# Two-layer graph network on 103,125 edges: the last group of edges loaded as two halves, and TensorE's last iteration written out

**Profile.** How to read it: one execution, slowest core, us unless ns; L and a number is a source line. 1 busy time by engine, 2 the same in 40 slices (tenths; PEclk the granted TensorE clock), 3 DMA queues, 4 the chain that set the end, 5 groups by cost and what they waited for, 6 DMA issues and landing times. The chain is left out here.

```text
span 2126.3 us, 42196 instructions
## 1 busy us (share of the span) xinstructions
PE 1717.5 (81%) x10678; PEld 1558.9 (73%) x10679; DVE 1000.5 (47%) x4060; ACT 430.4 (20%) x861; POOL 1541.2 (72%) x1630
## 2 busy tenths in 40 slices
PE   5888788888888888888837878878878878888886
PEld 2787788888878878888736767767767767777775
DVE  5666666666667667667622222222222222232232
ACT  3322322222232232232201111111111111111110
POOL 5677777777777777777547777777777777777773
PEclk9995655555555555555557767767776667777776
DMA  3222222222222222222122222222222222222221
GB/s 74 40 42 44 42 41 43 42 43 42 44 41 43 44 41 43 42 43 43 27 35 44 44 43 46 44 44 45 45 43 45 43 45 45 43 45 45 43 45 19
DMA packets 410383, 91.12 MB, mean 43 GB/s; under 512 B 373500, under 2 KB 384385, under 8 KB 410342
## 3 DMA queue, kind: packets, MB, share of 16 engines
q0 software_dynamic: 51712, 53.06, 12.9%
q1 hardware_dynamic: 347970, 34.24, 11.9%
q10 hardware_dynamic: 10660, 3.38, 0.6%
HBM read 86.43 MB, written 4.04 MB: 43 GB/s over the span
## 5 line engine op out<-in xcount | busy, mean ns | idle before, releaser
L426 POOL DMA_INDIRECT z<-source_rows,idx x1616 | 1532.9, 949 | 556.4 <-issue 491.4
L1412 DVE COPY zT<-banks 128x512 f32<-128x512 f32 x202 | 139.6, 691 | 736.6 <-PE banks L1307 622.6
L637 PEld LDWEIGHTS banks<-queryT,zT 97*128 97x128 f32 x1616 | 426.6, 328 | 5.2 <-issue 3.9
L1307 PE MATMUL banks<-ident,z 128*128 128x128 f32 x808 | 258.1, 370 | 209.4 <-DMA z<-source_rows,idx 161.3
L637 PE MATMUL banks<-queryT,zT 97*128 x1616 | 417.7, 362 | 3.1 <-issue 2.8
L627 PE MATMUL banks<-ident,z 128*128 128x128 f32 x808 | 295.8, 418 | 71.4 <-DMA z<-source_rows,idx 68.0
L1307 PEld LDWEIGHTS banks<-ident,z 128*128 128x128 f32 x808 | 176.0, 237 | 234.4 <-issue 169.8
L1316 PE MATMUL banks<-Wg,zT 128*128 128x128 f32 x1616 | 321.1, 361 | 0.0
L1334 PE MATMUL banks<-z,hid 128*128 128x32 f32 x1616 | 318.2, 309 | 1.4 <-ACT hid L1374 0.3
L1334 PEld LDWEIGHTS banks<-z,hid 128*128 128x128 f32 x1616 | 303.9, 262 | 20.1 <-ACT hid L1374 2.6
L1374 ACT ACTIVATE hid<-banks 128x512 f32<-128x512 f32 x202 | 120.6, 597 | 903.1 <-PE banks L1316 894.3
(11 more groups left out here) (168 smaller groups left out, 1538.2 us busy)
## 6 DMA issues: line engine op xcount, KB each, us to landing
z<-in_edge_attr_dram SPq DMA_DIRECT2D x404, 64.0 KB, 2.3
z<-source_rows,idx POOLq DMA_INDIRECT x1616, 2.4
idx<-in_src_dram SPq DMA_DIRECT2D x404, 2.0 KB, 1.6
tgt<-in_dst_dram SPq DMA_DIRECT2D x404, 2.0 KB
Wg<-target_rows SPq DMA_DIRECT2D x202, 16.0 KB
target_rows<-tile_targets ACTq DMA_DIRECT2D x25, 62.5 KB
source_rows<-X ACTq DMA_DIRECT2D x24, 31.2 KB
out_dram<-tile_out ACTq DMA_DIRECT2D x24, 31.2 KB
```

The source lines that it names most:

```text
L426: nc.gpsimd.indirect_dma_start(z[:, s, j, 0:D], None, table[:, :], bass.IndirectOffsetOnAxis(ap=idx[:, s, j:j + 1].bitcast(U32), axis=0)). ...
L637: last = nc.tensor.matmul(p_s[:, :, 0, j, :], zT[0:ZF, off % 2, j * P:(j + 1) * P], queryT[0:ZF, :, bass.ds(base, W)], start=True, stop=True)
L1307: last = nc.tensor.transpose(p_zt[:, off % 2, j * P:(j + 1) * P], z[:, s, j, :], ident[:, :])
L1412: nc.vector.tensor_copy(zT[:, off % 2, :], p_zt[:, off % 2, :]).then_inc(s_ztc2, 1)
```

**Timings so far.**

- time, median of 3: 2125.97 us (2124.62 to 2126.53)
- the profiled execution: 2128.22 us, span 2126.3 us
- PE busy: 1717.5 us, 81% of the span
- POOL (GpSimd) busy: 1541.2 us, 72%
- DVE busy: 1000.5 us, 47%
- ACT busy: 430.4 us, 20%
- indirect DMAs on POOL: 1616, 1532.9 us, 949 ns each
- TensorE clock granted, mean: 0.655

**Reference program.**

```python
def layer0(x, src, tgt, ea):                      # attention, 2 heads of 64
    h = layernorm(x, ln1_g, ln1_b)
    q, k, v = h @ Wq + bq, h @ Wk + bk, h @ Wv + bv
    e = ea @ We
    alpha = sum(q[tgt] * (k[src] + e)) / 8        # by head
    ex = exp(alpha - segment_max(alpha, tgt)[tgt])
    a = ex / (segment_sum(ex, tgt)[tgt] + 1e-08)
    out = segment_sum(a * (v[src] + e), tgt) @ Wp + bp + x
    return gelu(layernorm(out, ln2_g, ln2_b) @ W1 + b1) @ W2 + b2 + out

def layer1(x, row, col, ea):                      # messages
    m = relu(concat([x[row], x[col], ea]) @ mW1 + mb1) @ mW2 + mb2
    return relu(concat([x, segment_sum(m, col)]) @ uW1 + ub1) @ uW2 + ub2

x = _layernorm(x + layer0(x, src, dst, edge_attr_32))
x = _layernorm(x + layer1(x, src, dst, edge_attr_32))
```

**Patch.** The last group is loaded in another order. Where the 512 edges of a group lay four to a partition, those of group 201 lie as two halves of 256, each two to a partition. The first half holds the 213 edges and 43 padding edges, the second padding alone. Ids of both halves are loaded, edge features of the first only, and GpSimd gathers only the first two chunks (`LAST_J` = 2), in both layers. TensorE still transposes and multiplies four chunks; the last two hold what an earlier group left in the slot, and their target ids match no node. The semaphore counts for the last group follow. Because `it` has to be a Python number for `chunks_of` to tell the last group, TensorE's iteration 24 (`STEPS - 1`), in which it waits for group 201, is written out behind its loop in both layers. SyncE and GpSimd had the last two groups outside their loops before.

```diff
+LAST_J = -(-(EDGES - (G - 1) * GE) // P)
+assert J % LAST_J == 0
...
+def chunks_of(it, off):
+
+    return LAST_J if isinstance(it, int) and at(it, off) == G - 1 else J
...
+        src_last, dst_last = (v[(G - 1) * GE:EP].rearrange("(h p j) -> p h j", p=P, j=LAST_J) for v in (src, dst))
+        ea_last = ea[(G - 1) * GE:(G - 1) * GE + LAST_J * P, :].rearrange("(p j) d -> p j d", p=P)
+
+        def ends(it, off):
+
+            if chunks_of(it, off) < J:
+                return src_last, dst_last, ea_last
+            g = bass.ds(at(it, off), 1)
+            return (src_g[g, :, :].rearrange("g p j -> p g j"), dst_g[g, :, :].rearrange("g p j -> p g j"),
+                    ea_g[g, :, :, :].rearrange("g p j d -> p (g j) d"))
...
-            g = at(it, off)
-            sp.dma_start(idx[:, s, :], src_g[bass.ds(g, 1), :, :].rearrange("g p j -> p (g j)")).then_inc(s_idx1[s], 16)
-            sp.dma_start(tgt[:, s, :], dst_g[bass.ds(g, 1), :, :].rearrange("g p j -> p (g j)")).then_inc(s_tgt1[s], 16)
-            sp.dma_start(z[:, s, :, D:D + ED],
-                         ea_g[bass.ds(g, 1), :, :, :].rearrange("g p j d -> p (g j) d")).then_inc(s_ea1[s], 16)
+            sources, targets, features = ends(it, off)
+            cols = dict(j=chunks_of(it, off))
+            sp.dma_start(idx[:, s, :].rearrange("p (h j) -> p h j", **cols), sources).then_inc(s_idx1[s], 16)
+            sp.dma_start(tgt[:, s, :].rearrange("p (h j) -> p h j", **cols), targets).then_inc(s_tgt1[s], 16)
+            sp.dma_start(z[:, s, 0:chunks_of(it, off), D:D + ED], features).then_inc(s_ea1[s], 16)
...
-            a_round = STEPS + (1 if slot(off) < G - STEPS * RING else 0)
-            return 16 * J * (uses(it, off) + 1) + r * (16 * J * a_round)
+            s = slot(off)
+            a_round = 16 * J * STEPS + sum(16 * chunks_of(STEPS, k) for k in range(G - STEPS * RING) if k == s)
+            return 16 * J * uses(it, off) + 16 * chunks_of(it, off) + r * a_round
...
-            for j in range(J):
+            for j in range(chunks_of(it, off)):
                 nc.gpsimd.indirect_dma_start(
...
-            with nc.tensor.Fori(2 if first else 1, STEPS) as it:
+            with nc.tensor.Fori(2 if first else 1, STEPS - 1) as it:
                 later(it, True)
+            later(STEPS - 1, True)
...
-            with nc.tensor.Fori(1, STEPS) as it:
+            with nc.tensor.Fori(1, STEPS - 1) as it:
                 for off in range(1, RING + 1):
                     turn(it, off)
+            for off in range(1, RING + 1):
+                turn(STEPS - 1, off)
```

More of the change, by code:

```diff
@@ L403, in load_edges2 @@
                 sp.wait_ge(s_agg2, at(it, off) - RING + 1)
[L404 to L408, removed]
+            sources, targets, features = ends(it, off)
+            cols = dict(j=chunks_of(it, off))
+            sp.dma_start(idx[:, s, :].rearrange("p (h j) -> p h j", **cols), sources).then_inc(s_idx2[s], 16)
+            sp.dma_start(tgt[:, s, :].rearrange("p (h j) -> p h j", **cols), targets).then_inc(s_tgt2[s], 16)
+            sp.dma_start(z[:, s, 0:chunks_of(it, off), D:D + ED], features).then_inc(s_ea2[s], 16)
         def load_window(sp, off, base):
```

**Effect.** About level: a run takes 0.16% less time than it did.

The changed kernel takes 2122.02 us (median of 20 runs, 2119.43 to 2126.99), the kernel before 2126.53 us (median of 20, 2121.91 to 2130.4). The ratio is 0.9984, with a 95% interval of 0.9976 to 0.9991: 3.4 us less, between 1.9 and 5.1 us.

The account below looks back on a forecast made before the run. GpSimd's gathers, one every 1.25 us, were taken to bound each layer's end, the gain limited by TensorE's wait for the last. 2.5 + 0.4 = 2.9 us off 2126.0 gave 2123.1 us, range 2120.3 to 2126.6.

Parts of the forecast that it names:

- 2.5 us in the message layer: End of the message layer: without two gathers of 1.25 us, TensorE starts group 201 earlier, 2.5 us off.
- 0.4 us in the attention layer: End of the attention layer: TensorE waited only 0.41 us for the last group, so 0.4 of 2.5 us comes off.
- TensorE's wait for the last group: Message layer, group 201: data ready at 2098.76, TensorE done at 2098.59, so it waits 0.2 us instead of 2.67.
- The time from the begin of the last gather to the transpose: Message layer: 3.41 us, from 2097.84 to 2101.25, added to the last needed gather's begin at 2095.35.
- nothing from the written-out iteration: TensorE's iteration written out behind its loop: it removes no work, and the stall in each iteration stays.
- TensorE's stall of up to 2.1 us: Attention layer, once per iteration: read as loading of the window registers, which stays and is absorbed by later gather waits.
- The forecast danger: Written-out iterations near the end: straight code fetched late, some 4 us more each, about 2131 us; slower by over 0.2%: 0.06.
- a fixed length: Message layer's tail: everything behind TensorE's wait is a chain to the end, so 2.5 us off the wait counts fully.

**Why the prediction was right in size and wrong in two of its steps.**

The prediction was 2123.1 us, no change beyond 0.2%, from 2.5 us in the message layer and 0.4 us in the attention layer. Measured were 2122.02 us and 3.4 us less (1.9 to 5.1). That 2.9 and 3.4 us lie so near each other is in part luck: the attention layer gave nothing, about 0.7 us were lost at the change of layers, and the clock behind the last gathers, which the prediction did not count, stands on the other side.

**The main cause.** Two gathers fewer at the end of the message layer. With these left out alone, and the attention layer's four kept, the kernel took 2120.89 us against 2125.56 (ratio 0.9977, 0.9968 to 0.9986), which is all of the gain. GpSimd begins a gather every 1.25 us through the whole layer (807 steps in 1009.67 us), so its last gather begins 2.5 us earlier relative to its first: the stretch of gathers went from 1009.67 to 1007.01 us. With eight gathers more in the last group of that layer the kernel took 2136.89 us (ratio 1.0055, 1.0040 to 1.0069), 11.7 us more against 8 x 1.25 = 10.0. With no gather at all for that group it took 2121.22 us (0.9988, 0.9978 to 0.9997), no less than with two: the saving ends where TensorE no longer waits.

**Right: the gain comes from TensorE's wait in the message layer, and ends where that wait ends.** The prediction expected TensorE's wait for the last group to shrink from 2.67 to 0.2 us. In the trace after, TensorE does not wait. The time from the begin of the last gather to the transpose was taken from one trace, 3.41 us; where TensorE waited in other traces it was 2.92 to 3.19 us, and in the trace after at most 2.86. That the wait also bounds the gain is not borne out: the 4.9 us (3.0 to 6.8) with the message layer alone cut lie above the whole wait of 2.67 us, so something beside it gave time.

The 2.67 us, too, are one trace's. In the three profiles with the four gathers of the old layout in the message layer, TensorE waited 2.67 us (the kernel before), 1.77 us (only the attention layer cut) and not at all (only the iteration written out). An estimate from these three is that the wait itself gives about 1.5 us in the mean, and not 2.5.

**Wrong: 0.4 us from the attention layer.** With that layer alone cut the ratio was 0.9996 (0.9987 to 1.0005). An effect of 0.4 us could not be told from 0 by times, but the trace tells it: TensorE transposes the folded score maxima of each group once, and from one such transpose to the next it takes 4.68 us with four gathers and with two. The wait of 0.41 us for the data ended at 1048.41 us; VectorE finished masking and folding the next group only at 1051.89, and that chain releases the next turn at 1051.94. With the wait gone a wait of 0.66 us for VectorE stands in its place. The step that failed was to take a wait on TensorE for time on the path, without looking at what released the instruction that ends the turn.

**Wrong: nothing from the written-out iteration.** The prediction put TensorE's iteration written out at nothing either way. The times agree: alone it has a ratio of 1.0004 (0.9995 to 1.0013), and TensorE's stall of up to 2.1 us, once in each iteration of the attention layer, stays, in the written-out iteration too (1.81 us in the trace after). But the traces show a small cost. At the change of layers, where the kernel's code has a block between the layers that is passed over, TensorE's stall grew. The kernel before, then the trace after:

```profile
1070.66 1.10 PE L460 MATMUL banks<-U,tile_sums 97*125 97x65 f32 x4 [5.37 <-issue]
...
1070.24 1.10 PE L478 MATMUL banks<-U,tile_sums 97*125 97x65 f32 x4 [6.04 <-issue]
```

It was 6.04 to 6.20 us in all seven profiles of kernels with the iteration written out, whatever they gathered, against 5.37 us in the one profile of the kernel before. About 0.7 us are given back there. What in the longer code does it was not tried. The forecast danger, that TensorE would stall some 4 us more in each written-out iteration near the end, did not come.

**Missing: the clock of the tail.** The prediction gave the work behind the last transpose a fixed length. It has two. From the first transpose of group 201 to the end of the span it took 20.8 to 20.9 us in the profiles of the three kernels with two or no gathers left in the message layer, and 25.1 to 26.1 us in the five with four or more. The first three ran the last turns at a granted clock of 1.00, the other five at 0.50 (the kernel before after its first 0.9 us). At half the clock eight matmuls of a turn take 2.05 us instead of 1.14. The kernel before, then the trace after:

```profile
2108.12 2.05 PE L1316 MATMUL banks<-Wg,zT 128*128 128x128 f32 x8
...
2102.37 1.14 PE L1335 MATMUL banks<-Wg,zT 128*128 128x128 f32 x8
```

In two runs the order of events is plain: TensorE waited 5.24 us with two gathers more in the message layer's last group and 12.45 us with eight more, the clock fell within the wait, and the tail started at 0.50. The Trainium skill's page "TensorE: Matmul & The Clock Gate", section "HAM oscillation — how this bites in real kernels", describes a matmul kernel in which TensorE waits for a DMA so long in each step that the clock is lowered and the next step starts at the low clock; these two traces agree with it. In the kernel before the clock was still 1.00 when the wait of 2.67 us ended and fell 0.9 us later. In the other two with four gathers it had fallen before TensorE came to the last group at all, in the stretch from 2096 us (0.50 with the iteration written out alone, 0.51 with the attention layer alone cut). There the low clock of the tail was no consequence of the wait for the last gathers.

So the change can act twice: it takes the wait away, and it may leave the tail at full clock more often. The second is argued and not shown. For it speak the eight profiles, three against five, though in two of the five the clock fell before the gathers in question could matter; the interval of 3.0 to 6.8 us with the message layer alone cut, which lies above the 2.5 us of the gathers; and the single times. Of 20 runs of the changed kernel 14 took 2119.4 to 2123.4 us and 6 took 2124.65 to 2127.0; of the 20 of the kernel before, 5 took 2121.9 to 2123.7 us and 15 took 2124.6 to 2130.4. Two heaps would fit two lengths of the tail, with the short one more frequent after the change, but the tail's clock is known only for the profiled runs. Without a verdict stand 3.4 us (1.9 to 5.1) for the change itself and 2.6 us (0.8 to 4.5) for two gathers more, both of which 2.5 us alone would explain. How much of the 3.4 us is clock stays open; the pair of profiles, 7.6 us apart with 4.16 us of it in this tail, overstates it.

**What to carry to other kernels.**

Before work on a limiting engine is cut at the end of a stage, find how long the next engine waits for it, and then what releases the instruction after that: with the data's wait gone, another chain may set the same time, as VectorE's did in the attention layer. In this kernel a gain of a few gathers was only got where nothing else was due at that moment: at the end of the message layer and not in both layers.

A difference between two profiles should be cut at common marks and each piece compared with the times of many runs; here more than half of it (4.16 of 7.6 us) lay in a stretch that ran at full clock in one profile and at about half in the other.

**What the hardware showed that was not expected.**

- The last turns of TensorE took 11.77 us in the kernel before, all but the first 0.9 us of them at a granted clock of 0.50, and 7.61 us at 1.00 in the changed one, with the same instructions. That is 4.2 us, more than the two gathers that the change removes.
- A low clock can hide a wait for data: with the iteration written out alone, TensorE worked at 0.50 ahead of the last group, reached it at 2099.25 us, 2.84 us after the last gather began, and found the data landed. In the kernel before it was done 0.75 us after the last gather began, at full clock, and waited 2.67 us.
- With an iteration written out ahead of the change of layers, TensorE's stall at that change was 6.04 to 6.20 us in seven profiles, against 5.37 us in the one profile without.
